# Three pairs of PSUM banks in rotation for the expert layers of a token-mixing tower

## The diff under test

A table made while the program is built gives each block of layers 1 and 2, from the second layer-2 block of batch 1 on, the pair that was taken longest ago out of three: `Sp[0]`, `Sp[1]` and `PTB`. Each such block waits for the drain of the block that held its pair, whichever layer that was of. The order of TensorE's work and the instructions of the drains stay. In the last batch `Sp[1]` is kept for the output, so that the last three blocks of layer 2 take the other two pairs in turn.

```diff
+        PAIR = {"low": Sp[0], "high": Sp[1], "turns": PTB, "sums": MM}
+        bank_of = {("l2", 0, p): "sums" if p == 1 else "turns" for p in range(NPAIR)}
+        bank_of.update({("l1", n): "turns" if n < 4 else ("low", "high")[n % 2] for n in range(13)})
+        bank_of["l2", 1, 0] = "turns"
+        held_by = {"low": ("l1", 12), "high": "last_turn", "turns": ("l2", 1, 0)}
+        earlier = {("l2", 1, 0): ("l2", 0, 3)}
+        for b in range(1, NB):
+            for block in ([("l2", b, 0), ("l2", b, 1)] + [("l1", n) for n in L1_AT[b][0]] + [("l2", b, 2)]
+                          + [("l1", n) for n in L1_AT[b][1]] + [("l2", b, 3)]):
+                if block == ("l2", 1, 0):
+                    continue
+
+                pair = next(name for name in held_by if not (name == "high" and block[0] == "l2" and b == NB - 1 and block[2] > 0))
+                bank_of[block], earlier[block] = pair, held_by.pop(pair)
+                held_by[pair] = block
+        YL = "high"
...
         def l2_bank(b, p):
 
-            if (b, p) == (0, 1):
-                return yP[0]
-            return L2p[p % 2 if NPAIR * b + p >= NPAIR * (NB - 1) - 1 else 0]
+            return halves_of(bank_of["l2", b, p])
...
         def l1_bank(n):
-            return PTB if n < NMID else Sp[n % 2]
+            return PAIR[bank_of["l1", n]]
...
+            def bank_free(block):
+
+                before = earlier[block]
+                if before == "last_turn":
+                    pe.wait_ge(e2t_done, NB)
+                elif before[0] == "l1":
+                    pe.wait_ge(h1_done, 2 * before[1] + 2)
+                else:
+                    pe.wait_ge(t_done, 8 * before[1] + 2 * before[2] + 2)
+
             def layer1(n, free=None):
...
+                elif n < 13:
+                    pe.wait_ge(h1_done, 2 * n - 2)
                 else:
-                    pe.wait_ge(h1_done, 2 * n - 2)
+                    bank_free(("l1", n))
...
-                if n == 13:
-                    pe.wait_ge(e2t_done, NB)
...
+                elif b == 0:
+                    pe.wait_ge(t_done, 6)
                 else:
-                    pe.wait_ge(t_done, at(8 * b + 2 * p - (2 if NPAIR * b + p >= NPAIR * (NB - 1) - 1 else 0)))
-                if (b, p) == (NB - 2, 3):
-                    pe.wait_ge(h1_done, 8 * (NB - 1) + 6)
+                    bank_free(("l2", b, p))
                 pe.wait_ge(h1_done, 8 * b + 2 * p + 2)
```

More of the change, by code:

```diff
@@ L188, in tower @@
         L1p = [[Sp[i][:, CH * c:CH * c + CH] for c in range(2)] for i in range(2)]
-        L2p = [[PTp[0][:, :], PTp[1][:, :]], L1p[0]]
-        yP = [[M0, M1], L1p[1]]
         Q0, Q1 = L1p[1]
@@ L291, in tower, with y_pair, y_bank, halves_of @@
         L1_AT.update({5: (range(25, 27), range(27, 29)), 6: (range(29, 31), range(31, 32)), 7: ((), ())})
+        PAIR = {"low": Sp[0], "high": Sp[1], "turns": PTB, "sums": MM}
[13 more added lines that the diff above has]
+        YL = "high"
+        def y_pair(b):
+            return PAIR[YL if b == NB - 1 else "sums"]
+        def y_bank(b, half):
+            return y_pair(b)[:, CH * half:CH * half + CH]
+        def halves_of(pair):
+            return [PAIR[pair][:, 0:CH], PAIR[pair][:, CH:2 * CH]]
         def l2_bank(b, p):
-            if (b, p) == (0, 1):
-                return yP[0]
-            return L2p[p % 2 if NPAIR * b + p >= NPAIR * (NB - 1) - 1 else 0]
+            return halves_of(bank_of["l2", b, p])
         def place(t):
@@ L890, in y_copy @@
                 act.wait_ge(tr_ready, at(b - 1))
-                copy(yT[b % 2][:, :], Q0 if b == NB - 1 else M1).then_inc(y_done, 1)
+                copy(yT[b % 2][:, :], y_bank(b, 0 if b == NB - 1 else 1)).then_inc(y_done, 1)
             act.wait_ge(pe_steps, nth("c_l3", 1))
@@ L1263, in y_sum @@
                 dve.wait_ge(y_done, at(b + 1))
-                dve.tensor_tensor(yT[b % 2][:, :], yP[b // (NB - 1)][0], yT[b % 2][:, :], ALU.add).then_inc(ysum_done, 1)
+                dve.tensor_tensor(yT[b % 2][:, :], y_bank(b, 0), yT[b % 2][:, :], ALU.add).then_inc(ysum_done, 1)
             def out_add(b):
@@ L1270, in out_add @@
                 dve.tensor_tensor(O32[b % 2][:, :, :].rearrange("p (c i) d -> p c (i d)", c=2),
-                                  (Sp[1] if b == NB - 1 else MM)[:, :].rearrange("p (c s) -> p c s", c=2)[:, :, 0:QG * D],
+                                  y_pair(b)[:, :].rearrange("p (c s) -> p c s", c=2)[:, :, 0:QG * D],
                                   Hb(b).rearrange("p (c i) d -> p c (i d)", c=2), ALU.add).then_inc(o_done, 1)
@@ L1714, in layer3 @@
                     pe.wait_ge(h1_done, 8 * NB)
+                    pe.wait_ge(t_done, 8 * b + 2)
                 pe.wait_ge(t_done, at(8 * b + 2 * j + 2))
@@ L1717, in layer3 @@
                     for c in range(2):
-                        ins = pe.matmul(Q0[64 * c:64 * c + 64, :], Wof[:, 2 * j + c, :], t2[b % 2][2 * j + c],
+                        ins = pe.matmul(y_bank(b, 0)[64 * c:64 * c + 64, :], Wof[:, 2 * j + c, :], t2[b % 2][2 * j + c],
                                         start=(j == 0), stop=(j == NPAIR - 1), skip_group_check=True)
@@ L1724, in layer3 @@
                         rows = slice(64 * h, 64 * h + 64)
-                        ins = pe.matmul(yP[b // (NB - 1)][h][64 * c:64 * c + 64, :], Wof[rows, 2 * j + c, :], t2[b % 2][2 * j + c][rows, :],
+                        ins = pe.matmul(y_bank(b, h)[64 * c:64 * c + 64, :], Wof[rows, 2 * j + c, :], t2[b % 2][2 * j + c][rows, :],
                                         start=(j == 0), stop=(j == NPAIR - 1), skip_group_check=True)
@@ L1742, in turn_out @@
                 for i in range(QG):
-                    ins = by_quarters(yP[b // (NB - 1)], 64 * i, yT[b % 2][:, 128 * i:128 * i + 64], yT[b % 2][:, 128 * i + 64:128 * i + 128])
+                    ins = by_quarters([y_bank(b, 0), y_bank(b, 1)], 64 * i, yT[b % 2][:, 128 * i:128 * i + 64], yT[b % 2][:, 128 * i + 64:128 * i + 128])
                 ins.then_inc(tr_ready, 1)
```

## What the kernel has to compute

```python
h = einsum('bfd,edh->bfeh', x, W1) + b1          # expert layer 1
h = relu(bn(h, g1, be1, m1, v1))
h = einsum('bfeh,ehk->bfek', h, W2) + b2         # expert layer 2
h = relu(bn(h, g2, be2, m2, v2))
y = einsum('bfeh,ehd->bfed', h, Wo) + bo         # layer 3
out = einsum('bfed,fe->bfd', y, w)               # w: softmax over the experts
```

## Where the time went without the edit

| what | before |
|---|---|
| median of three runs | 364.19 us |
| profiled execution: time, span | 364.89 us, 363.0 us |
| TensorE busy | 341.9 us (94%) |
| VectorE busy | 262.6 us (72%) |
| ScalarE busy | 196.2 us (54%) |
| TensorE on the chain that ended last | 87% |
| 295 to 305 us: TensorE, VectorE, ScalarE busy | 9.83, 6.64, 4.10 us |

### Its profile

One profiled execution on the slowest core, in us unless ns is written; L12 is line 12 of the kernel. 1 busy time (PEld: TensorE's weight loads), 2 busy tenths in 40 slices (PEclk: granted clock), 3 DMA queues, 4 the chain that ended last, 5 costly groups with the idle time before them and its releaser, 6 DMA issues.

```text
span 363.0 us, 8696 instructions
## 1 busy us (share of the span) xinstructions
PE 341.9 (94%) x3062; PEld 163.1 (45%) x3062; DVE 262.6 (72%) x583; ACT 196.2 (54%) x404; POOL 130.9 (36%) x202
## 2 busy tenths in 40 slices
PE   4889999999999999999999999899999999999984
PEld 2665435445445445445445645544454333333321
DVE  3221967879989979989979989968735566766662
ACT  0124647556656657657657588765854434345310
POOL 7051121634554553563563563545606500000000
PEclk9999999999999999999999999999989999999999
DMA  6999850911901900900000000000000011110012
GB/s 157 219 218 207 155 101 2 214 20 45 192 0 43 190 1 12 218 1 0 2 1 3 0 2 0 3 2 0 3 1 2 2 31 29 33 29 13 20 31 58
DMA packets 28993, 20.47 MB, mean 56 GB/s; under 512 B 12280, under 2 KB 28832, under 8 KB 28960
## 3 DMA queue, kind: packets, MB, share of 16 engines
q1 hardware_dynamic: 28352, 19.91, 27.5%
q10 hardware_dynamic: 608, 0.12, 0.2%
HBM read 17.93 MB, written 2.10 MB: 55 GB/s over the span
## 4 chain that ended last, share of the span: by engine, by line
PE 87%; issue 4%; ACT 3%; DVE 3%; POOL 1%; DMA 1%; SPq 0%; DVEq 0%; POOLq 0%; ACTq 0%
PE Sp L1439 15%; PE PTB L1451 8%; PE MM L1494 8%; PE PTB L1703 7%; PE MM L1725 7%; PE Sp L1587 6%; PE MM L1361 6%; PE MM L1364 5%; PE MM L1423 2%; PE MM L1338 2%; PE MM L1342 2%; PE Sp L1310 2%; PE PTB L1410 1%; PE Sp L1753 1%; PE PTB L1462 1%
## 5 line engine op out<-in xcount | busy, mean ns | idle before, releaser
L1439 PE MATMUL Sp<-eT,G 64*64 64x512 f32 x512 | 63.3, 600 | 0.7 <-issue 0.6
L596 ACT ACTIVATE PT<-PTB 128x512 f32<-128x512 f32 (+3 forms) x88 | 38.7, 485 | 40.9 <-PE PTB L1451 38.2
L452 POOL TENSOR_SCALAR_AFFINE_SELECT EP<-EP 128x128 f32<-128x128 f32 x64 | 24.8, 388 | 94.4 <-ACT EP L659 86.5
L965 DVE TENSOR_SCALAR_CACHE_REDUCE EP<-Sp,sr 128x1024 f32<-128x1024 f32 x32 | 40.3, 1279 | 6.3 <-PE Sp L1439 6.0
L965 DVE TENSOR_SCALAR_CACHE_REDUCE SN<-Sp,sr 128x1024 f32<-128x1024 f32 x32 | 39.9, 1278 | 2.6 <-PE Sp L1439 2.6
L1439 PEld LDWEIGHTS Sp<-eT,G 64*64 64x64 f32 x512 | 17.2, 132 | 32.3 <-issue 31.6
L975 DVE SCALAR_TENSOR_TENSOR SN<-SN,EP 128x384 f32<-128x384 f32 (+7 forms) x32 | 27.3, 854 | 3.9 <-ACT EP L666 2.6
L1494 PE MATMUL MM<-PT,e 128*64 128x512 f32 (+3 forms) x168 | 30.1, 494 | 0.0
L1587 PE MATMUL Sp<-E2T,W1f 64*64 64x512 f32 x224 | 29.8, 628 | 0.0
L1259 DVE SCALAR_TENSOR_TENSOR EP<-PTB,negc,PTd 128x512 f32<-128x512 f32 x28 | 19.7, 745 | 13.6 <-PE PTB L1703 13.6
L666 ACT ACTIVATE EP<-SN,negm 128x256 f32<-128x256 f32 (+6 forms) x31 | 23.3, 752 | 0.0
(11 more groups left out here) (341 smaller groups left out, 673.3 us busy)
## 6 DMA issues: line engine op xcount, KB each, us to landing
XW<-in_x_dram SPq DMA_DIRECT2D x6, 1024.0 KB, 10.4
X<-in_x_dram SPq DMA_DIRECT2D x6, 1024.0 KB, 9.5
out_dram<-xc SPq DMA_DIRECT2D x8, 256.0 KB, 2.6
XW<-in_x_dram SPq DMA_DIRECT2D x2, 576.0 KB, 7.7
X<-in_x_dram SPq DMA_DIRECT2D x2, 576.0 KB, 13.6
XW<-in_x_dram SPq DMA_DIRECT2D x2, 448.0 KB, 11.0
X<-in_x_dram SPq DMA_DIRECT2D x2, 448.0 KB, 14.1
EP<-in_L_tok_W_dram SPq DMA_DIRECT2D x2, 144.0 KB, 3.1
```

The lines of the kernel that those rows point to most:

```text
L452: pool.affine_select(out=blk_, in_=blk_, compare_op=ALU.is_ge, fill=0.0, base=0, pattern=[[-1, 128]], channel_multiplier=1).then_inc(tri_d ...
L596: return act.activation(dst, src, ACT.Copy)
L965: dve.tensor_scalar(W4[p % 4], Sp[p % 2][:, :], -SCALE, sr[q][:, place(t), 0:1], ALU.mult, ALU.min, accum_out=negm[q][:, t:t + 1]).then_in ...
L1439: ins = pe.matmul(Sp[p % 2][64 * s:64 * s + 64, CH * c:CH * c + CH], G[q][rows, 128 * t + 64 * s:128 * t + 64 * s + 64], eT[q][rows, :], **ON)
```

## Measured

Run time stayed within half a per cent, down by 0.39%.

The changed kernel takes 363.63 us (median of 22 runs), the kernel before 365.05 us (median of 22 runs, of which the 364.19 us above was the first three). The ratio is 0.9961 with a 95% interval of 0.9942 to 0.998: 1.4 us less, with an interval of 0.7 to 2.1 us.

A forecast was written before the change was run, and what follows sets the result against it. TensorE was taken to set the pace, busy 9.8 of every 10 us in expert batches 1 to 4. Four batches gaining 0.28 us each sum to 1.1 us, giving 363.1 us, between 362.3 and 364.1.

The forecast's parts named there:

- The wait and its place: Batches 1 to 4: fourth layer-2 block waits for VectorE's drain of the third, losing about 0.35 us; none in batch 5.
- The new wait, for ScalarE: Fourth layer-2 block takes the second layer-1 block's pair, whose ScalarE drain ends 0.46 us before TensorE is free.
- The way to slower: ScalarE later by one 1.15 us drain: fourth block starts at 303.04, not 302.65, in four batches; 1.6 us more, 365.8 us.
- The second wait: First layer-3 block needs the output add, queued behind the gated pieces; a batch gains some 0.28 us, not 0.35.
- The term that was mis-sized: Per-batch gain at the first layer-3 block: some 0.28 us of about 0.35 lost, the output add limiting it.
- Batches and the sum: Batches 1 to 4 gain 0.28 us each, 1.1 us in all; batch 6 and tail keep nearly the same order of pairs.
- The level: Whole-kernel time forecast at 363.1 us, between 362.3 and 364.1; 0.96 chance of within 1%.

## Afterwards

### Why the prediction was right, and where its sizes were off

The main cause of the gain is one wait in each of the batches 1 to 4: the fourth layer-2 block no longer waits for VectorE to drain the third one from the same pair of banks. With that block alone moved to another pair, in an otherwise unchanged kernel, the stretch from the thirteenth layer-1 block to the last turn of the output fell by 1.05 us; the whole change gave 1.15 us there; and with the other blocks rotating and that block put back, only 0.11 us was left. TensorE's granted clock was 1.00, its full speed, all through that stretch in every trace. The timed difference, 1.4 us with an interval of 0.7 to 2.1 us, agrees with it; a second timing of the changed kernel, 12 runs, gave a ratio of 0.9984 (0.9949 to 1.0019) and settles nothing by itself.

- *The wait and its place.* The prediction said that TensorE stands idle once in a batch, ahead of the fourth layer-2 block, and nowhere in batch 5. That held: the block started 1.21 us after the layer-1 block ahead of it before, and 0.86 us after it in the changed kernel, while the block in batch 5 was not late in either. The rule of the Trainium skill, "PSUM — Partial Sum Buffer", section "Summary: rules for kernel authors", is that a drain that overlaps matmuls wants them in a different bank. In this trace the block that took the pair under drain had to wait for the end of the drain and started 0.35 us late, and the block that took another pair did not wait.
- *The new wait, for ScalarE.* The prediction said that the moved block waits for ScalarE's drain of a layer-1 block instead, and that this ends 0.46 us before TensorE is free. In batch 2 of the trace after, it ends at 303.63 us and the block starts at 304.09: 0.46 us. The way to slower, a ScalarE later by one drain, did not come, because the order of its drains is the same. Half of the weight loads of the moved block now run during the matmuls of the block ahead, from 303.68 on, where the first loaded together with its first matmul before (both at 302.65). The Trainium skill, "TensorE: Matmul & The Clock Gate", section "Architectural detail: the array is 16× 32×32, not 1× 128×128", says that the engine's queue can pull a weight load ahead of matmuls in flight. The trace agrees where the wait ahead of the load is over in time: the drain ended at 303.63, the load followed at 303.68, and the block ahead had TensorE from 303.23 to 304.09.
- *The second wait, which caps the gain.* The prediction put the gain of a batch at 0.28 us and not at all that was lost, because the first layer-3 block needs the output add, which queues behind the third block's drain on VectorE. The wait came as said, and the size fits to 0.01 us: 10.35 us a batch fell to 10.07. This closeness is in part luck. From the last layer-1 block to the first of layer 3 a batch gained 0.31 us (2.12 to 1.81); that first block of layer 3 then took 0.05 us longer, which the forecast did not have, and the other blocks gave 0.02 us. The forecast had layer 3 start 0.03 us behind its first weight load, where both started together, so that its errors nearly cancelled. With the add done ahead of that drain, in the changed kernel, the batch fell to 9.92 us and layer 3 started without a gap.
- *The term that was mis-sized.* The prediction called 0.35 us a batch lost and 0.28 won, so that the output add would withhold 0.07 us. With both waits gone a batch is 10.35 - 9.92 = 0.43 us shorter, so the add withheld 0.15 us: layer 3 started 0.09 us late (0.95 in place of 0.86 us after the fourth layer-2 block), and its first block, whose weights now loaded together with its first matmul, took 1.77 us to the next block in place of 1.72. The forecast had put this last cost at nothing.
- *Batches and the sum.* The forecast was 4 x 0.28 = 1.1 us. The trace gives 0.31 us in batch 1 and 0.85 us in batches 2 to 4 together, 0.04 us lost in batch 5 (10.80 to 10.84, which holds the longer first block of layer 3 of batch 4), 0.03 us gained in batch 6 (10.04 to 10.01), and a tail of 13.32 us both times: 1.15 us by the ends. That the other blocks rotate too was worth 0.1 us in all.
- *The level.* 363.1 us was counted from a median of three runs of the kernel before, 364.19 us; over 22 runs it is 365.05 us. That level is 0.86 us higher, and 1.1 us off it would be 363.95 us. The measured 363.63 us lies 0.3 us below that, well within the interval of the timed difference, and 0.5 us above the forecast. It is the level that puts it there, and it says nothing of the expert part.

### What to carry to other kernels

Moving the one late block to another bank brought 1.05 of the 1.15 us here: look for the block whose weight load waits for a drain, and give it a bank whose drain ended earlier, on another engine if need be. Before adding up what the wait costs, read which wait would end next; here the output add took 0.15 of 0.43 us, a third. A rotation of fixed depth is only as good as the order it runs over: where two blocks of another kind stand between two of one kind, three places back is the block of its own kind again, with the same engine's drain, and delaying that drain by an addition put ahead of it cost 0.59 us in batch 5.

### What the runs showed that was not expected

In these traces the scatter of the whole kernel comes from outside the part under study. Among the six traces the thirteenth layer-1 block starts between 280.76 and 284.10 us, a spread of three times the gain, while the expert stretch of the changed kernel repeats to 0.02 us. TensorE's granted clock parts them: the three traces in which it was 1.00 up to 60 us have that block at 280.76 to 281.51 us, the three with a drop there at 283.58 to 284.10 us. (All six show another drop between 260 and 280 us.)

In the changed kernel's first profile the clock averaged 0.83 from 10 to 20 us. The first sixteen patch matmuls there, before and then after:

```profile
13.35 1.95 PE L1338 MATMUL MM<-XW,Wef 128*64 128x256 f32 x16 [1.11 <-DVE Wef L925]
```

```profile
13.75 3.00 PE L1363 MATMUL MM<-XW,Wef 128*64 128x256 f32 x16 [2.77 <-DVE Wef L950]
```

They came 0.40 us later, behind an idle time of 2.77 us in place of 1.11, and took 3.00 us in place of 1.95. With the sixteen behind them it was 5.29 us in place of 3.60 up to the next group, 1.69 us more. The 0.40 and the 1.69 us make up the 2.07 us by which the thirteenth block came later, within 0.02 us. In the changed kernel's second profile, and in that of the kernel with the output add done earlier, the clock averaged 0.66 from 30 to 40 us, between the levels of 2.4 and 1.2 GHz, after ten microseconds in which TensorE was busy for 8.25 and 8.18 us at 1.00. The profile of the changed kernel with its fourth layer-2 block put back, at 8.09 of 10 us in the same stretch, kept 1.00, so what set off that drop stays open. There the drop cost 3.22 us in a group of matmuls and those up to the fourth group behind it (7.80 us, 32.54 to 40.34, in place of 4.58, 32.39 to 36.97), nearly all of the 3.34 us between the two starts.
